# Masks of three attention units a period moved between TensorE, ScalarE and VectorE

**Trace summary.** One profiled execution on the slowest core, in us unless ns is written; L12 is line 12 of the kernel. 1 busy time (PEld: TensorE's weight loads), 2 busy tenths in 40 slices (PEclk: granted clock), 3 DMA queues, 4 the chain that ended last, 5 costly groups with the idle time before them and its releaser, 6 DMA issues.

```text
span 657.0 us, 13159 instructions
## 1 busy us (share of the span) xinstructions
PE 638.6 (97%) x3795; PEld 368.7 (56%) x3795; DVE 531.4 (81%) x1462; ACT 574.4 (87%) x1086; POOL 545.3 (83%) x524
## 2 busy tenths in 40 slices
PE   8989999999999999999999999999999999999897
PEld 7654555555555555555555555555555565655343
DVE  4988888988888898888889888888888878878622
ACT  3469999999999999999999999999999999988662
POOL 4223898989999898999989899998989999797982
PEclk9999999999999999999999999999999999999999
DMA  7541643655544364554436455443645443444602
GB/s 233 128 98 32 174 109 94 160 131 146 125 116 110 90 169 122 145 130 106 121 97 162 114 147 141 109 104 95 169 114 146 98 114 91 111 109 113 146 17 81
DMA packets 61062, 79.12 MB, mean 120 GB/s; under 512 B 9152, under 2 KB 35904, under 8 KB 60992
## 3 DMA queue, kind: packets, MB, share of 16 engines
q1 hardware_dynamic: 60992, 78.29, 47.1%
HBM read 19.01 MB, written 8.39 MB: 42 GB/s over the span
## 4 chain that ended last, share of the span: by engine, by line
PE 71%; issue 10%; POOL 8%; DVE 7%; ACT 3%; DMA 0%; SPq 0%; ACTq 0%; POOLq 0%
PE ps_attn L553 16%; PE ps_prob L611 12%; PE ps_job L668 9%; POOL sums L466 7%; PE ps_job L685 7%; PE ps_max L529 7%; PE ps_job L678 5%; PE ps_prob L607 4%; PE ps_max L570 4%; PE ps_max L611 3%; DVE masked_out L768 2%; PE ps_max L640 2%; ACT probsT L935 2%; DVE inv_sum L836 1%; DVE attnT L845 1%
## 5 line engine op out<-in xcount | busy, mean ns | idle before, releaser
L768 DVE CUSTOM_DVE_ANT_0 masked_out<-ps_max,mask 128x512 f32<-128x512 f32 x512 | 323.5, 684 | 25.3 <-PE ps_max L529 25.3
L466 POOL TENSOR_TENSOR sums<-sums,probsT 128x512 f32<-128x512 f32 x240 | 300.5, 1294 | 0.9 <-ACT probsT L935 0.9
L935 ACT ACTIVATE probsT<-ps_prob 128x512 f32<-128x512 f32 x384 | 225.2, 593 | 21.8 <-PE ps_prob L611 15.3
L466 POOL TENSOR_TENSOR sums<-probsT 128x512 f32<-128x512 f32 x128 | 161.0, 1291 | 70.1 <-ACT probsT L935 70.1
L611 PE MATMUL ps_prob<-stacks 98*128 98x512 f32 x384 | 172.8, 450 | 1.4 <-ACT ps_prob L948 1.2
L553 PE MATMUL ps_attn<-probsT,v_sb 128*32 128x512 f32 x1024 | 136.1, 604 | 2.9 <-ACT probsT L935 1.3
L611 PEld LDWEIGHTS ps_prob<-stacks 98*128 98x128 f32 x384 | 71.9, 187 | 113.7 <-ACT ps_prob L948 63.0
L948 ACT ACTIVATE ps_prob<-maskT 128x512 f32<-128x512 f32 x213 | 127.7, 599 | 3.8
L948 ACT ACTIVATE ps_max<-maskT 128x512 f32<-128x512 f32 x128 | 76.1, 595 | 6.2 <-DVE row_max L768 6.1
L935 ACT ACTIVATE probsT<-ps_max 128x512 f32<-128x512 f32 x128 | 75.7, 592 | 4.6
L529 PE MATMUL ps_max<-parts 32*128 32x512 f32 x512 | 68.7, 494 | 4.3 <-ACT probsT L935 1.5
(11 more groups left out here) (119 smaller groups left out, 916.5 us busy)
## 6 DMA issues: line engine op xcount, KB each, us to landing
stacks<-parts SPq DMA_DIRECT2D x384, 128.0 KB, 2.5
y<-in_x_dram SPq DMA_DIRECT2D x16, 512.0 KB, 5.4
out_dram<-y SPq DMA_DIRECT2D x32, 256.0 KB, 2.5
x_in<-in_x_dram SPq DMA_DIRECT2D x15, 512.0 KB, 3.5
adj_raw<-in_adj_dram SPq DMA_DIRECT2D x1, 1024.0 KB, 7.7
stacks<-max_rows SPq DMA_DIRECT2D x64, 8.0 KB, 1.8
x_in<-in_x_dram SPq DMA_DIRECT2D x4, 128.0 KB, 2.2
wq_raw<-in_L_gnn_Wq_dram SPq DMA_DIRECT2D x1, 256.0 KB, 3.1
```

The costliest lines, as they stand in the source:

```text
L466: pool.tensor_tensor(sums[g][:, j, :], first, probsT[k][:, j, :], ALU.add).then_inc(added, 1)
L768: dve.tensor_tensor_reduce(masked_out[i % 2][:, :], ps_max[j][:, :], mask[:, t, :], 1.0, -3e38, ALU.add, ALU.max, row_max[n % DT][:, j, t: ...
L935: act.activation(probsT[k][:, j, :], bank_of(q)[:, :], ACT.Exp).then_inc(probs_ready, 1)
```

**Old kernel.**

| | before |
|---|---|
| time, median of 3 | 658.39 us |
| profiled execution | 658.81 us, span 657.0 us |
| TensorE busy | 638.6 us (97%) |
| VectorE busy | 531.4 us (81%) |
| ScalarE busy | 574.4 us (87%) |
| GpSimd busy | 545.3 us (83%) |
| mask matmuls L607 | 157, mean 424 ns |
| masks by ScalarE L948 | 213 in ps_prob, mean 599 ns; 128 in ps_max, mean 595 ns |
| masks by VectorE L786 | 14, median 672 ns |

**Task.**

```python
def _L0_gnn_ref(x, adj, Wq, bq, Wk, bk, Wv, bv, Wo, bo):   # x: 16 x 512 x 256, 8 heads of 32
    q = (x @ Wq + bq).reshape(b, n, H, HD)
    k = (x @ Wk + bk).reshape(b, n, H, HD)
    v = (x @ Wv + bv).reshape(b, n, H, HD)
    scores = jnp.einsum('bqhd,bkhd->bhqk', q, k) / jnp.sqrt(jnp.float32(HD))
    scores = scores + (1.0 - adj)[None, None, :, :] * -1000000000.0
    attn = jax.nn.softmax(scores, axis=-1)
    out = jnp.einsum('bhqk,bkhd->bqhd', attn, v).reshape(b, n, d)
    return out @ Wo + bo
h = jnp.maximum(_layernorm(x, axis=-1), 0.0)
return x + _L0_gnn_ref(h, adj, ...)
```

**Patch.** VectorE writes the mask of the first head not only in slot 3 of each period but in slots 0 and 7 too, which ScalarE wrote before, and that of the unit in ps_max[0] in slot 6, between its second and third maximum of that slot. ScalarE writes the mask of the second unit of slots 0 and 7 and of the fourth unit of slot 6, which TensorE multiplied in before. VectorE's share holds from slot 8 to 117, ScalarE's from 0 to 117. In batches from 4 on, one of four tiles of statistics for the layer norm moves from slot 7 to 8.

```diff
     SCALAR_SOON = (1, 4, 5, 6)
-    SCALAR_FOURTH = (1, 5)
-    SCALAR_SECOND = (1, 3, 4, 5, 6)
-
-    VECTOR_FIRST = (3,)
+    SCALAR_FOURTH = (1, 5, 6)
+    SCALAR_SECOND = (0, 1, 3, 4, 5, 6, 7)
+
+    VECTOR_FIRST = (0, 3, 7)
+
+    VECTOR_THIRD = (6,)
...
         def by_vector(q):
-            return not by_matrix(q) and q % G == 0 and q // G % SLOTS in VECTOR_FIRST and SLOTS <= q // G < LIGHT_SLOT
+            s, j = divmod(q, G)
+            if by_matrix(q) or not SLOTS <= s < LIGHT_SLOT:
+                return False
+            return (j == 0 and s % SLOTS in VECTOR_FIRST) or (j == third(s) and s % SLOTS in VECTOR_THIRD)
 
         def seeded(q):
 
             def kind(i):
-                return seeded_max if i % G == third(i // G) else seeded_first if by_vector(i) else seeded_prob
+                return seeded_vector if by_vector(i) else seeded_max if i % G == third(i // G) else seeded_prob
...
-            return [SLOTS * (b - 4) + i for i in (6, 7, 7, 8)]
+            return [SLOTS * (b - 4) + i for i in (6, 7, 8, 8)]
...
-            def seed_first(s):
-
-                q = s * G
+            def seed(s, j):
+
+                q = s * G + j
                 if not 0 <= q < GROUPS * TT * G or not by_vector(q):
                     return
                 wait(dve, probs_ready, bank_user(q) + 1)
+                if j == third(s) and has_group((s + MAX_AHEAD) // TT):
+                    dve.wait_ge(max_taken, maxima(s, 0))
                 dve.tensor_scalar(bank_of(q)[:, :], maskT[:, q // G % TT, :].bitcast(fp32), MASK_SCALE, None,
-                                  ALU.mult).then_inc(seeded_first, 1)
+                                  ALU.mult).then_inc(seeded_vector, 1)
...
                 maximum(s, 0)
                 maximum(s, 1)
+                seed(s, third(s))
                 maximum(s, 2)
...
                 low_h(s)
-                seed_first(s + 1)
+                seed(s + 1, 0)
                 layer_norm(s)
```

More of the change, by code:

```diff
@@ L172, in gnn_attention @@
         seeded_max = sem("seeded_max")
-        seeded_first = sem("seeded_first")
+        seeded_vector = sem("seeded_vector")
         scores_done = sem("scores_done")
```

**Effect.** Change in run time: +0.42%.

The changed kernel takes 660.94 us (median of 6 runs, 660.63 to 661.72) against 658.3 us before (657.8 to 659.54): a ratio of 1.0042, 95% interval 1.0032 to 1.0052. It is slower by 2.6 us.

What follows compares the result with a forecast made beforehand. TensorE was taken to bound the kernel: 43 x 0.23 = 9.9 us saved would give 648.5 us. Expecting only 0.4 of 0.69 us a period, 5.6 us over some 14 periods, it predicted 653.0 us, range 648.3 to 658.5.

Steps and rivals of the forecast that it cites:

- TensorE sets the pace: Five periods of eight slots: TensorE busy 37.99 of 38.20 us, so its queue was taken to bound the kernel.
- priced at the 0.23 us: Slots 0, 6 and 7: each removed mask matmul saves 0.23 us of TensorE's queue, 9.9 us for 43.
- its new masks come just in time: ScalarE's masks for slot 7's second head and slot 6's fourth arrive just in time; its load stays, no cost given.
- the 0.23 us there would be mostly lost: Slot 7: its end hangs on ScalarE's copy, VectorE's low part and four maxima, so 0.23 us is mostly lost.
- Slot 0 was counted as a gain: Slot 0: its second head's mask matmul leaves TensorE, one of three a period, worth 0.23 us.
- The way to the other side: Slots 0 and 1: 2.0 us more puts VectorE behind, 14 periods x 0.7 us, 662 us; chance of slower 0.12.

**Why the prediction of 653.0 us was wrong.**

The kernel was forecast to become 0.8% faster, at 653.0 us in a range of 648.3 to 658.5. It took 660.94 us against 658.3 us, 0.42% slower (1.0032 to 1.0052 as a ratio).

**The main cause.** In slot 6 of each period the next slot's first matmuls (the quad) wait for ScalarE's exponential on the bank ps_max[0], and the change made this exponential 0.15 us later. ScalarE's new mask for the fourth unit stands right behind the exponential that frees its bank, so it starts 0.61 us behind it where an independent instruction starts 0.48 us behind; the slot went from 4.46 to 4.61 us. With the same instruction writing to a tile that needs no wait, the slot took 4.46 us again and the kernel 658.87 us, 2.1 us less than the changed one. With the change undone in slot 6 alone, the kernel took 658.23 us, 2.7 us less. A second loss, of 1.3 us, lies in the first period (below).

**"TensorE sets the pace" was the step that failed.** It was read from 37.99 of 38.20 us busy, and each of the removed mask matmuls was priced at the 0.23 us that it takes in TensorE's queue. The price was right and the path was not: in these slots the next quad comes when ScalarE's exponential or ScalarE's mask in ps_max[0] allows it, not when the mask matmuls are gone. (The prediction counted 43 masks; 42 were moved.) With 42 of them left out of the kernel before, and nothing put in their place, that kernel took 657.86 us: a ratio of 0.9995 (0.9986 to 1.0004), where 42 x 0.23 = 9.7 us were to be gained. Two waits of TensorE behind the missing matmuls grew by 0.22 us each: at the quad behind slot 6 from 0.51 to 0.73 us, and at slot 7's unit in ps_max[0], which needs ScalarE's mask, from 0.15 to 0.37 us. These waits stood in the trace before the change. They did not show in the busy share: matmuls overlap, one lasts 0.40 us and the next starts 0.23 us behind it, so a wait of some tenths of a microsecond lies under the tail of the one before, and TensorE looks 99% busy in the later periods.

The Trainium skill warns of this on the page Perfetto Trace Analysis, section Identifying the Most-Contended Engine: matmul busy time is no good measure of how close TensorE is to its limit, since matmuls are pipelined; it names the FLOP utilization and the weight loads' busy share instead. This case agrees: matmuls were 97% busy and weight loads 56% over the kernel before, and less matmul work gave no time.

**ScalarE: named, not priced.** It was said that ScalarE runs almost without a gap in slots 6 and 7, that its load stays the same and that its new masks come just in time. The load did stay (35.92 to 36.04 us in 38.20). But a swap of one ScalarE mask for another is not free when the new one depends on the instruction just ahead. That term was left at nothing, and it is +0.15 us in slot 6, 13 to 14 times. Its price stood in the trace of the kernel before: at the head of the same slot a ScalarE mask follows the exponential that frees its bank, and starts 0.61 us behind it (299.98 to 300.59).

The page Perfetto Trace Analysis of the Trainium skill, section DVE / Act Engine Instruction, gives a reason: the next instruction may begin to read once the one ahead has executed, while the semaphore is only sent when its writes are acknowledged. This trace agrees as far as it shows: independent instructions of 0.58 us start 0.48 to 0.52 us apart, the dependent one 0.61 us.

**Slot 7: the amount was foreseen, for a wrong reason.** The forecast was that the 0.23 us there would be mostly lost, since the next quad waits for the last of four maxima behind VectorE's low part. Mostly lost it was: 4.51 to 4.55 us before, 4.47 after, 4.49 with the matmul merely left out. But the last maximum ends 0.38 us before that quad, and 0.34 us in the changed kernel; where a last maximum did hold a quad (in slot 6, with the roles of VectorE and ScalarE swapped) the quad began 0.13 us behind its end. What did not move in slot 7 is ScalarE's mask in ps_max[0], for which TensorE's third unit waits: it starts 2.48 us behind the slot's quad before, 2.47 after and 2.49 with the matmul left out. In the first period, where the change made it start at 2.96 instead of 2.49 us, the slot grew by 0.46 us, with the last maximum done 0.82 us before the quad. That the amount came out right is luck; that this mask sets the slot is read from the traces, and no run moved it alone.

Slot 0 was counted as a gain and gave none (4.55 to 4.57 us in all three kernels). It is the same there: the unit in ps_max[0] loads its weights 3.18 us behind the quad before (311.66 - 308.48) and 3.17 us after (312.73 - 309.56), some 0.1 us after ScalarE's mask there is done; with the change TensorE's weight loads idle 0.25 us ahead of it.

**VectorE was not the danger.** The way to the other side that was named, with 662 us, had VectorE fall behind in slots 0 and 1 under its additional 2.0 us a period (its own terms add up to 662.6). Slots 0 and 1 did not move (4.55 and 4.95 us). Its busy time grew by 1.7 us and not 2.0 (33.09 to 34.76), since it is in part hidden under the next instruction: the mask at 302.41 lasts 0.69 us and the next maximum starts at 303.01. Its mask in ps_max[0] in slot 6 puts its last maximum 0.6 us later, and the trace names that maximum as what the next quad's weight load waited for, 0.89 us. It is not the cause: with VectorE's sequence kept as it is and only ScalarE's fourth mask given back to TensorE, the slot took 4.29 us and the kernel 656.25 us, 0.9966 of the time before (0.9955 to 0.9978), although TensorE does 14 matmuls more than in the changed kernel. ScalarE with one mask less in slot 6 was worth 0.17 us a period (4.46 to 4.29). So the mask handed to VectorE was a gain, and the one handed to ScalarE to spare TensorE work cost 0.32 us: 0.17 for one more instruction and 0.15 for its wait.

**The first period was not looked at.** VectorE takes masks from slot 8 on, ScalarE from slot 0 on, so in slots 6 and 7 of the first period ScalarE gets two masks and gives none away. These slots took 5.31 and 4.96 us against 4.65 and 4.50: the exponential on ps_max[0] in slot 6 started 4.60 instead of 3.93 us behind the quad, and ScalarE's mask in ps_max[0] in slot 7 2.96 instead of 2.49. With the first period left as it was, the kernel took 659.68 us, 1.26 us less. In the two profiles the loss has two parts: 1.1 us at the start, and about 1.1 us in the 13 periods behind it (0.80 us in 12 of them and 0.30 in the last), where slot 6's 0.15 us is partly offset by slot 7's gain of some 0.05. The two add up to 2.2 us of the 2.6 measured. The runs tell the same: 2.07 us for the wait in slot 6 and 1.26 for the first period, of which 0.14 is counted in both, less some 0.7 us gained in slot 7, give 2.5 us. The rest was not pursued.

**GpSimd.** The profile after lists GpSimd for 53% of the chain that ended last, against 8% before. Its work and its waits hardly changed: 34.90 and 34.76 us busy a stretch, and 14.7 and 15.4 us of waiting for ScalarE's exponentials between 200 and 400 us, in 11 waits of up to 1.5 and 1.6 us. An engine that waits for ScalarE in this way doesn't set the pace. This is argued from the trace; no run took work from GpSimd.

**What to carry to other kernels.**

Before work is taken from the busiest engine, look at what it waits for next behind that work: a wait of a few tenths of a microsecond at each later step takes back the whole gain, and pipelined matmuls hide such waits in the busy share. When an instruction moves to an engine that runs nearly without gaps, count not only its duration but whether it depends on the instruction just ahead of it there; the trace may already hold such a pair to read the price from. And where a trace names one engine as the last releaser of a wait, look how long before the end of the wait that engine was done, and whether another one released the next instruction of the same group even later, as here ScalarE's exponential for the quad's matmul against VectorE's maximum for its weight load. A change that starts at different slots for different engines also needs its first period looked at by itself.

**What the runs showed of the hardware.**

ScalarE's instructions of 128 x 512 last 0.57 to 0.60 us in the profile, but independent ones start 0.48 to 0.52 us apart. A mask that waits for the exponential directly ahead starts 0.61 us behind it, before the change (299.98 to 300.59) and after (302.59 to 303.20). A quad started 0.13 us behind the end of VectorE's maximum that held it, and 0.14 to 0.15 us behind the end of ScalarE's exponential that held it. Matmuls of 128 x 512 lasted 0.40 us in the profile and started 0.23 us apart at a granted clock of 1.00. The same mask took 0.60 us into PSUM and 0.62 us into SBUF. VectorE wrote it in 0.67 us into a bank of ps_prob, and in 0.69 us between its maxima into ps_max[0].
